# Identity matmuls into a free PSUM bank in three gaps of TensorE, in a state-space, expert and attention layer

## What was changed

A function is added that issues `count` bf16 matmuls of the 128 x 128 identity with itself, broadcast to 512 columns, into one PSUM bank, with no semaphore. It is called with 32 matmuls in half 0 of both expert stages, between the wait for the routing rows and the wait for the weights, and with 30 in the attention stage, ahead of its first heads. Nothing reads what they write.

```diff
                 pe.wait_ge(s_row, 2 * m + c + 1)
+                if c == 0:
+                    keep_busy(3, 32)
                 pe.wait_ge(s_wd, 16 * (m + 1))
                 tokens(0, 0)
...
+            def keep_busy(n_bank, count):
+                for _ in range(count):
+                    nc.tensor.matmul(bank[n_bank][:, :], identb[:, :], identb[:, None, :].to_broadcast([P, 4, P]), start=True, stop=True, skip_group_check=True)
...
                     att_scores(0, 0, 0)
                     att_max(0, 0)
                     att_project(1, 1)
+                    keep_busy(1, 30)
                     pe.wait_ge(a_w, 16 * 10)
                     att_step(0, 0, 0)
```

## The computation

```python
x = x + ssm(layernorm(x))          # x: 8 x 512 x 128, inner width 256, 16 states, scan over 512 steps
x = x + ffn(layernorm(x))          # 8 experts, top 2 of a router, hidden 512
x = x + attention(layernorm(x))    # 16 heads of width 8; mask: (j % 32 == 0) | (|i - j| <= 64)
x = x + ffn(layernorm(x))

# ffn, per expert e
g = xf @ Wgate[e].T
u = xf @ Wup[e].T
h = g * sigmoid(g) * u
out = out + h @ Wdown[e].T * weights[:, e:e + 1]
```

## The kernel as it stood

| what | value |
|---|---|
| median of 3 runs | 1859.98 us (1855.66 to 1863.1) |
| the profiled execution | 1849.28 us, span 1847.5 us |
| busy: TensorE, VectorE, ScalarE, GpSimd | 82%, 58%, 40%, 37% |
| mean granted TensorE clock | 0.912 |
| idle of TensorE ahead of expert layer 1, of the attention's heads, of expert layer 2 | 11.73, 7.66, 10.93 us |
| granted clock at 600 to 610, 610 to 620, 620 to 640 us | 0.65, 0.50, 0.83 |
| granted clock at 930 to 940, 940 to 950, 950 to 960, 960 to 970 us | 1.00, 0.55, 0.50, 0.93 |
| granted clock at 1500 to 1510, 1510 to 1520, 1520 to 1530 us | 0.54, 0.50, 0.60 |
| two 512-column bf16 matmuls with `identb` (L1477) at a clock of 0.50, at 1.00 | 1.04, 0.60 us |
| one such matmul (L1461) at 0.50, at 1.00 | 0.61, 0.39 us |
| VectorE busy at 940 to 950, 950 to 960, 960 to 970, 970 to 980, 980 to 990 us | 0.00, 0.00, 5.21, 9.03, 9.06 of 10 us |

### Its profile

How to read it: one execution, slowest core, us unless ns; L and a number is a source line. 1 busy time by engine, 2 the same in 40 slices (tenths; PEclk the granted TensorE clock), 3 DMA queues, 4 the chain that set the end, 5 groups by cost and what they waited for, 6 DMA issues and landing times. The chain is left out here.

```text
span 1847.5 us, 25699 instructions
## 1 busy us (share of the span) xinstructions
PE 1510.1 (82%) x7892; PEld 786.0 (43%) x7917; DVE 1074.3 (58%) x1700; ACT 745.4 (40%) x1176; POOL 691.0 (37%) x480
## 2 busy tenths in 40 slices
PE   5877877888766599899878879988987869999980
PEld 2333333333332366566523333433433336665660
DVE  7898889889888343245338366466454634432342
ACT  5545645555532244345332523423432224443430
POOL 4677667758647308330160010110110060426006
PEclk8999989989968799999978889999997879999995
DMA  5331111112310212221340202211210021213112
GB/s 164 115 114 70 47 69 69 65 50 69 130 46 23 83 40 83 67 66 52 73 88 5 53 10 44 53 27 29 53 39 15 3 93 30 69 54 83 41 50 77
DMA packets 105221, 111.27 MB, mean 60 GB/s; under 512 B 17826, under 2 KB 96164, under 8 KB 100516
## 3 DMA queue, kind: packets, MB, share of 16 engines
q1 hardware_dynamic: 96932, 93.22, 17.8%
q0 software_dynamic: 8192, 16.79, 3.2%
HBM read 77.19 MB, written 32.37 MB: 59 GB/s over the span
## 5 line engine op out<-in xcount | busy, mean ns | idle before, releaser
L642 POOL TENSOR_TENSOR dbu<-u,wd_sb 128x1024 f32<-128x1024 f32 x128 | 300.3, 2351 | 116.5 <-DVE h L1764 115.6
L1902 DVE TENSOR_TENSOR hid<-sg,score 128x512 f32<-128x512 f32 x156 | 107.2, 687 | 294.6 <-PE score L1292 285.7
L1234 PE MATMUL score<-hc,ident 128*128 128x512 f32 x512 | 267.0, 647 | 4.5 <-DVE gated L1741 4.5
L1764 DVE TENSOR_TENSOR_SCAN h<-bank,dbu 128x512 f32<-128x512 f32 x176 | 209.2, 1210 | 51.6 <-ACT bank L914 29.1
L2025 DVE RECIPROCAL otn<-bank 128x512 f32<-128x512 f32 x32 | 107.4, 3358 | 190.0 <-PE bank L1538 190.0
L914 ACT ACTIVATE bank<-dt,a_neg 128x512 f32<-128x512 f32 x176 | 119.3, 686 | 161.7 <-DVE h L1764 151.3
L700 POOL DMA_INDIRECT xnT<-sorted_y,row x96 | 90.9, 946 | 228.3 <-DMA sorted_y<-y_sb 200.4
L1309 PEld LDWEIGHTS bank<-wd_sb,hidT 128*128 128x128 f32 x1248 | 152.7, 193 | 47.7 <-issue 47.5
L1309 PE MATMUL bank<-wd_sb,hidT 128*128 x1248 | 166.5, 277 | 3.3 <-ACT hidT L945 3.3
L1292 PE MATMUL bank<-wg_sb,xgT 128*128 x312 | 165.6, 613 | 2.6 <-ACT xgT L931 2.6
L1292 PE MATMUL score<-wu_sb,xgT 128*128 x312 | 163.0, 605 | 0.0
(11 more groups left out here) (231 smaller groups left out, 2264.4 us busy)
## 6 DMA issues: line engine op xcount, KB each, us to landing
wd_sb<-b_rows SPq DMA_DIRECT2D x32, 1024.0 KB, 4.7
xg<-sorted_x SPq DMA_DIRECT2D x156, 64.0 KB, 1.9
sorted_y<-y_sb SPq DMA_DIRECT2D x156, 64.0 KB, 1.6
qk_parts<-qk_p SPq DMA_DIRECT2D x8, 768.0 KB, 3.7
qs<-qk_parts SPq DMA_DIRECT2D x96, 64.0 KB
ks<-qk_parts SPq DMA_DIRECT2D x96, 64.0 KB
sorted_x<-zeros SPq DMA_DIRECT2D x2, 2496.0 KB, 11.7
wd_sb<-in_L_ffn_Wdown_dram SPq DMA_DIRECT2D x2, 2048.0 KB, 8.0
```

The lines of the kernel that those rows point to most:

```text
L642: nc.gpsimd.tensor_tensor(dbu[:, n % 2, :, :], u[:, p, :, :], b_sb[:, n % (2 * QUAD), None, :].to_broadcast([P, J, L]), ALU.mult).then_inc ...
L1234: mm = nc.tensor.matmul(bank_y[j][:, :], ident[:, :], hc[:, q, j, :], start=(n == 0), stop=(n == NS - 1))
L1764: vec.tensor_tensor_scan(h[:, n % 2, j, :], decay[(J * n + j) % DECAYS][:, :], dbu[:, n % 2, j, :], 0.0, ALU.mult, ALU.add).then_inc(s_h, 1)
L1902: vec.tensor_tensor(hid[:, p, :], sg[:, p, :], bank[2 + p][:, :], ALU.mult).then_inc(s_hd, 1)
```

## A guess before measuring

The change could win only through TensorE's clock behind three DMA waits: 5.5 us in attention plus 2.5 us in the expert layers gives 8 us, taking 1859.98 to about 1852 us, range 1845 to 1859.

## On the chip

The kernel needs nearly the same time, 0.41% more.

The changed kernel took 1867.7 us in the median (1861.31 to 1874.57, 13 runs), the kernel before 1859.76 us (1848.71 to 1867.66, 13 runs): a ratio of 1.0041, 95% interval 1.0021 to 1.006. It is slower by 7.9 us. A second measurement beside other kernels gave 1.0024 (0.9995 to 1.0054).

A forecast was written before the change was run, and what follows sets the result against it.

The forecast's parts named there:

- Later stages hold the same work: Stages after the filled gaps: same work as before, with their clock shifting a few us either way.
- The attention's heads: Behind the 7.66 us attention gap: 6.9 us of slow clock before the first denominator product; 5.5 us taken as gain.
- the gathers or VectorE's queue: In the attention's heads: possible holdups that could reduce the 6.9 us passed on; 5.5 us was taken.
- The expert layers: First gate products behind both expert gaps: at most about 1.8 us saved per layer; 2.5 of 3.6 us counted.
- The risk named: Ahead of the expert layers: fillers take about 9 us of 11.73, leaving up to 2.7 us idle; clock may fall again.
- A filler: Cost in the gaps: about 0.43 us cold, 0.22 warm; thirty warm take 6.6 us, thirty-two starting cold about 9 us.
- The strongest way to slower: Fillers stay cold, overrun expert gaps by 2 and 3 us, attention's clock falls: about 1865 us; over 0.5% slower 0.07.

## Looking back

### Why the prediction was wrong

The prediction was 1852 us with a range of 1845 to 1859; measured were 1867.7 us against 1859.76 us before, slower instead of faster.

**The main cause** is where the fillers put the code behind them. They add 62 matmuls, each with its weight load, to TensorE's program ahead of the attention loop. At the loop's jump back the kernel before idles once, about 1.5 us up to its first matmuls with `qs`; the changed kernel idles as long there and, after four matmuls, another 2.05 us, in which no semaphore or engine holds it. TensorE ran at half clock from about 1232.2 to 1252 us, and the step took 77.6 us instead of 66.9, while the gain up to there was 5.8 us. Of the 10.7 us, 2.05 are the second idle; a step that lost the clock without a second idle took 75.2 us, so the half clock is the larger part.

That the second idle comes from the position of the code is shown. With the 94 matmuls cut to one column, so that they only stand in the program, it stood behind the same matmul. With six fillers fewer ahead of the loop it moved by exactly six matmuls, and with six more it vanished. As the second pass begins, a 16 KB packet of the DMA queue "instruction" starts (at 1232.11 us in the changed kernel, whose first matmul there is at 1231.73), and the second idle ends 2.4 to 2.6 us after that start in all four profiles that have one. So it is a wait for code. The times agree: the kernel of one-column matmuls was as slow as the changed one (1.0052, 1.0015 to 1.0088), and with six fillers more the kernel took 1856.57 us against 1863.31 for the kernel before beside it (0.9965, 0.994 to 0.999). The Trainium skill states this in "Runtime: NRT & Kernel Launch", section "Instruction fetch mechanics": code comes in 16 KiB blocks of 256 instructions, and "Branching breaks sequential prefetch". By that rule a loop whose first instructions are the last of a block waits at a jump back for that block and then, at once, for the next. The traces agree, with packets of 16 KB and a second wait of 1.1 to 2.3 us. That page calls the crossing of a block mostly hidden; right behind a jump it was not, by those 1.1 to 2.3 us.

That the second idle brings the half clock is less certain. In three profiles the clock was full behind the first idle and fell 0.7 to 1.3 us behind the second. In the changed kernel's first profile it fell between the two. Of the six profiles without a second idle five kept the clock and one lost it.

Point by point:

- *"Later stages hold the same work; their clock may shift by a few us either way."* This is the step that failed. The work was the same; its place in the program was not, and the step at the loop's jump back took 10.7 us more. The rows that warned of it lay in the trace before: an idle of 1.46 us with "issue" as its cause, at the one jump back of that loop.
- *The attention's heads would start at full clock and win 5.5 us.* Right in sum: they won all 6.9 us of the slow clock, but began 1.2 us later than before, with the work ahead 0.7 us earlier, which left 5.1 us. What took the rest was the late start, and not the gathers or VectorE's queue. The lead stood over three more steps. The engine that mattered was TensorE, with VectorE waiting for its first product.
- *The expert layers would win 2.5 of 3.6 us.* Too high. In the first layer the fillers ended 3.51 us before the data came and the gate product still took 2.07 us; in the second they left 1.49 us and won 1.7 us in one profile; in another of the same kernel 3.12 us were left and nothing was won. The risk named, up to 2.7 us idle in which the clock may fall again, was the right one and larger than thought.
- *A filler costs 0.43 us cold and 0.22 warm.* Right: thirty warm ones took 6.65 us and 32 from cold 8.37 us, inside both gaps.
- *The strongest way to slower* was fillers that stay cold and overrun the gaps, 1865 us. That time was near, the reason was not: none overran.

What stays open: with 126 matmuls of one column ahead of the loop the second idle was absent, but the median ratio was 1.0032 (1.0002 to 1.0063), with executions in two heaps that lie at least 8 us apart; only the faster heap was traced, and what makes the slower one is not known. A single idle of 1.60 us also lost the clock in one profile (a step of 75.2 us with the expert fillers alone). So the slow step is there in all four profiles that have the second idle, and in one of the six that do not; how often one idle brings it was not measured. The traces show when a packet of code was loaded, and not which instructions it held. In the first profile the changed kernel also lost 4.3 us in the last heads and 3.3 us near the router's products of the second expert layer, at half clock; when it was profiled again neither was lost.

### What to carry to other kernels

Instructions added ahead of a hardware loop move its first instruction, and the jump back can then idle twice; compare the "issue" idles at each jump back before and after any change of the instruction count, and try a few instructions more or fewer before judging the change itself. A filler pays only if it reaches close to the real work and the engine behind it sets the pace. In the expert layers the products ran at full clock with 1.40 to 1.51 us left over, in part at half clock with 2.66 and 2.77 us, and the gate product took its full 2.07 us with 3.12 us and more; ahead of the heads 2.59 us left over kept the clock and 4.08 us lost it. A control with the same instructions and no work helps to tell the effect of position from that of the work; it needs its trace beside its time.

### What the runs showed of the hardware that was not expected

- Two idles with only four short matmuls between them, 3.3 us in sum with every matmul on record (1.23 and 2.05 us), went with a step 10.7 us longer. TensorE was busy without a break from 1235 us on, with matmuls of 51 rows of weights and identity pairs, and its clock stayed at half until 1252 us. In the first expert layer of the kernel before, TensorE took up work at 622.66 us, and the gate product at 628.60 us was back at 1.02 us.
- Nearly the same idle lengths decide differently from run to run. At the jump back, up to the first matmul with `qs`, 1.38 to 1.52 us kept the clock in eight profiles, and 1.55 and 1.60 us lost it in two. Behind the fillers of the second expert layer 1.49 us kept it, and 2.77 us did not hold it for the second product.
- A 16 KB packet of the queue "instruction" took 0.9 to 1.3 us at the jump backs, and where TensorE waited for the second one it went on 2.4 to 2.6 us after the packet had started.
- The time of one kernel on one chip spread over 26 us (1848 to 1874) with the same code, and its mean granted clock with it (0.915 in the fastest execution, 0.900 in the slowest); a difference of 0.4% needed ten or more executions of each.
